# A graph layer on one core: weighting item by item, scores spread in three bfloat16 parts, one-hots of the destinations on ScalarE

### Which function is being tuned?

```python
xn = layernorm(x)
h_all = einsum('nf,rof->rno', xn, W).reshape(r, n, h, d)      # r = h = 8, d = 32
h_src = h_all[edge_type, src]; h_dst = h_all[edge_type, dst]  # 50000 rows each
scores = einsum('ehd,hd->eh', h_src, attn_src) + einsum('ehd,hd->eh', h_dst, attn_dst)
scores = where(scores > 0, scores, 0.2 * scores)
amax = maximum(segment_max(scores, dst), 0.0)
w = exp(scores - amax[dst]);  w = w / (segment_sum(w, dst) + 1e-12)[dst]
gnn = segment_sum(h_src * w[..., None], dst)
# linear attention: k = elu(k) + 1, q = elu(q) + 1
mix = (q @ (k^T v per head)) / (q . sum of k) @ Wproj + bproj
x = x + gnn + mix
x = x + ffn(layernorm(x))      # 8 experts of 1024, the best 2 of each token, GELU
```

### Which lines change?

- VectorE weighs each item in an instruction of its own, 16 of 128x256 a group instead of 4 of 128x1024.
- The one-hots of the destinations are bfloat16 and are built by ScalarE as relu(1 - |d - p|), in two passes, at other places in the order.
- The destination scores are split after the first stage into three bfloat16 parts whose sum they are, and TensorE spreads each block with three bfloat16 matmuls into one sum. GpSimd waits for the last split before its first gather.
- The context of the linear attention takes one matmul a half (the sum of k is a column of ones beside v), in the other orientation, with one transpose at the end.
- SyncE loads no weights of the experts before the last three groups' rows are in.

```diff
+        s_dtab = at(node.lo, NT, R * H)
...
+        s_parts = buf(NT, 3, R * H, dt=BF16)
...
-        ohT = buf(2, G // 2, P)
+        ohT = buf(2, G // 2, P, dt=BF16)
...
+            for n in range(NG - RING, NG):
+                sp.wait_ge(rows_in[n % RING], 16 * G * (n // RING + 1))
...
             sp.wait_ge(q_made, NT)
             for e in range(3):
                 load_w1(e)
...
+            pool.wait_ge(scores_split, 5)
             for n in range(NG):
...
+            for kv in kv_of:
+                step(v.memset(values(kv)[:, :, P:], 1.0))
+            step(v.tensor_scalar(ncol[:], pcol[:, 0:1], -1.0, None, ALU.mult))
...
+            def split_scores(c):
+                dve.wait_ge(stab_copied, 5 * c + 5)
+                raw, parts = s_dtab[:, 5 * c:5 * c + 5], s_parts[:, 5 * c:5 * c + 5]
+                for q in range(3):
+                    step(v.tensor_copy(parts[:, :, q], raw))
+                    step.settle()
+                    if q < 2:
+                        step(v.tensor_tensor(raw, raw, parts[:, :, q], ALU.subtract))
+                        step.settle()
+                dve.sem_inc(scores_split, 1)
...
-            def one_hot(n, half):
-                dve.wait_ge(dl_in[half], 16 * (n + 1))
-                if n:
-                    dve.wait_ge(spread_made, 2 * n + half - 1)
-                v.tensor_scalar(ohT[:, half], dl_b[:, half], pcol[:, 0:1], None, ALU.is_equal).then_inc(ohT_made, 1)
...
-                part = ring[:, place(n, 4 * w):place(n, 4 * w) + 4, :].rearrange("p k (h d) -> p (k h) d", h=H)
-                v.tensor_tensor(part[:, :, 0:DH], part[:, :, 0:DH], part[:, :, DH:].broadcast_to([P, 4 * H, DH]), ALU.mult).then_inc(weighed, 1)
+                for k in range(4):
+                    item = ring[:, place(n, 4 * w + k), :].rearrange("p (h d) -> p h d", h=H)
+                    last = v.tensor_tensor(item[:, :, 0:DH], item[:, :, 0:DH], item[:, :, DH:].broadcast_to([P, H, DH]), ALU.mult)
+                last.then_inc(weighed, 1)
...
-                        step(v.tensor_tensor(ctxT[:, a], psum[:, 5, a * P:(a + 1) * P], bdm[:], ALU.mult))
-                        step(v.tensor_scalar(k_sum[:, a], hmask[:, a], psum[:, 5, D + a:D + a + 1], None, ALU.mult))
+                        lo = a * (P + 2)
+                        step(v.tensor_tensor(ctx_sb[:, a], psum[:, 5, lo:lo + P], bdm[:], ALU.mult))
+                        step(v.tensor_scalar(k_sum[:, a], hmask[:, a], psum[:, 5, lo + P:lo + P + 1], None, ALU.mult))
...
-            one_hot(0, 0)
-            one_hot(0, 1)
+            for c in range(4):
+                split_scores(c)
+            split_scores(4)
...
                     scores_of(n + 1)
-                if far:
-                    one_hot(n + 2, 0)
                 if here:
                     weigh(n, 1)
...
                 mix_b(first)
-                if far:
-                    one_hot(n + 2, 1)
                 if here:
                     weigh(n, 3)
...
+            def spread_one_hot(n, half):
+                act.wait_ge(dl_in[half], 16 * (n + 1))
+                if n:
+                    act.wait_ge(spread_made, 2 * n + half - 1)
+                step(a_.activation(ohT[:, half], dl_b[:, half], ACT.Abs, bias=ncol[:, 0:1]))
+                step.settle()
+                a_.activation(ohT[:, half], ohT[:, half], ACT.Relu, bias=ones[:, 0:1], scale=-1.0).then_inc(ohT_made, 1)
...
                 mix_a(first)
+                if far:
+                    spread_one_hot(n + 2, 0)
                 if here:
                     one_hots(n, 2)
                     copy_slots(n, 1, b[1])
...
                 mix_a(second)
+                if far:
+                    spread_one_hot(n + 2, 1)
                 if near:
                     one_hots(n + 1, 0)
                     act.wait_ge(arg_made, n + 2)
...
-                    last = mm(psum[:, 4, k * R * H:(k + 1) * R * H], ohT[:, half, k],
-                              s_dtab[:, bass.ds(blocks[half * G // 2 + k], 1), :].rearrange("p a s -> p (a s)"))
+                    b = blocks[half * G // 2 + k]
+                    for q in range(3):
+                        last = mm(psum[:, 4, k * R * H:(k + 1) * R * H], ohT[:, half, k],
+                                  s_parts[:, bass.ds(b, 1), q, :].rearrange("p a s -> p (a s)"), q == 0, q == 2)
...
-                        k_a, v_a = kv[0:rows_, a * P:(a + 1) * P], kv[0:rows_, D + a * P:D + (a + 1) * P]
-                        mm(psum[:, 5, a * P:(a + 1) * P], v_a, k_a, False, False, skip_group_check=True)
-                        last = mm(psum[:, 5, D + a:D + a + 1], k_a, ones[0:rows_, 0:1], False, False, skip_group_check=True)
+                        lo = a * (P + 2)
+                        last = mm(psum[:, 5, lo:lo + P + 1], kv[0:rows_, a * P:(a + 1) * P], values(kv)[0:rows_, a],
+                                  False, False, skip_group_check=True)
...
-            pe.wait_ge(stab_copied, NT)
+            pe.wait_ge(scores_split, 5)
```

More of the change, by code:

```diff
@@ L148, in gps_layer @@
         wa_sb = node(KC, 2 * R * H)
+        s_dtab = at(node.lo, NT, R * H)
         wrel_sb = node(R, KC, D)
         buf = Region(C0, 49164)
-        s_dtab = buf(NT, R * H)
+        s_parts = buf(NT, 3, R * H, dt=BF16)
         temps_from = buf.lo
@@ L179, in gps_layer @@
         wp_sb = buf(KC, D)
-        kv_sb = buf(2 * D)
+        kv_sb = buf(2 * D + KC)
         k_pos = buf(D)
-        ctxT = buf(KC, P)
+        ctx_sb = buf(KC, P)
+        ctxT = q_exp = buf(KC, P)
         k_sum = buf(KC, H)
         m_sb = buf(KC, D)
-        q_exp = buf(KC, P)
         q_pos = k_pos.rearrange("p (a n) -> p a n", a=KC)
+        qT_from = buf.lo
         qT = buf(2, KC, P)
+        buf(KC)
         qr = buf(KC, P)
-        kv_of = [kv_sb, qT.rearrange("p q a n -> p (q a n)")]
+        kv_of = [kv_sb, at(qT_from, 2 * D + KC)]
         pos_of = [k_pos, qr.rearrange("p a n -> p (a n)")]
@@ L194, in gps_layer, with values @@
         head_row = buf(D)
+        def values(kv):
+            return kv[:, D:].rearrange("p (a w) -> p a w", a=KC)
         tmp = Region(temps_from, temps_to)
@@ L269, in gps_layer @@
         ndl = sb("ndl", [P, IT])
+        ncol = sb("ncol", [P, 1])
         hmask = sb("hmask", [P, KC, H])
@@ L317, in gps_layer @@
             sem, ("weighed", "oh_made", "sum_made", "sum_added", "slots_copied"))
-        kv_made, kv_taken, kv_ready, ctx_added, ctx_ready, m_made, m_copied = map(
-            sem, ("kv_made", "kv_taken", "kv_ready", "ctx_added", "ctx_ready", "m_made", "m_copied"))
+        kv_made, kv_taken, kv_ready, ctx_added, ctx_ready, ctxT_made, ctxT_copied, m_made, m_copied = map(
+            sem, ("kv_made", "kv_taken", "kv_ready", "ctx_added", "ctx_ready", "ctxT_made", "ctxT_copied", "m_made", "m_copied"))
+        scores_split = sem("scores_split")
         q_made, q_taken, q_ready, den_made, den_ready, invT_made, invT_copied = map(
@@ L871, in mix_a @@
                 if beat == NT:
-                    dve.wait_ge(m_made, 1)
-                    v.tensor_copy(m_sb, psum[:, 7].rearrange("p (a o) -> p a o", a=KC)).then_inc(m_copied, 1)
+                    dve.wait_ge(ctxT_made, 1)
+                    v.tensor_copy(ctxT, psum[:, 7, 0:D].rearrange("p (a n) -> p a n", a=KC)).then_inc(ctxT_copied, 1)
                 t = beat - NT - 1
@@ L895, in mix_b @@
                     for a in range(KC):
-                        step(v.tensor_tensor(ctxT[:, a], psum[:, 5, a * P:(a + 1) * P], bdm[:], ALU.mult))
-                        step(v.tensor_scalar(k_sum[:, a], hmask[:, a], psum[:, 5, D + a:D + a + 1], None, ALU.mult))
+                        lo = a * (P + 2)
+                        step(v.tensor_tensor(ctx_sb[:, a], psum[:, 5, lo:lo + P], bdm[:], ALU.mult))
+                        step(v.tensor_scalar(k_sum[:, a], hmask[:, a], psum[:, 5, lo + P:lo + P + 1], None, ALU.mult))
                     step.settle()
                     dve.sem_inc(ctx_ready, 1)
+                if beat == NT:
+                    dve.wait_ge(m_made, 1)
+                    v.tensor_copy(m_sb, psum[:, 7].rearrange("p (a o) -> p a o", a=KC)).then_inc(m_copied, 1)
                 t = beat - NT - 1
@@ L1307, in mix_a @@
                     a_.activation(kv[:, 0:D], psum[:, 7, 0:D], ACT.Exp)
-                    a_.copy(kv[:, D:], psum[:, 7, D:]).then_inc(kv_taken, 1)
+                    a_.copy(values(kv)[:, :, 0:P], psum[:, 7, D:].rearrange("p (a e) -> p a e", a=KC)).then_inc(kv_taken, 1)
                 t = beat - NT - 1
@@ L1327, in _ @@
             act.wait_ge(lag_clear, 1)
+            spread_one_hot(0, 0)
+            spread_one_hot(0, 1)
             for beat in range(EARLY):
@@ L1332, in _ @@
             for n in range(-1, NG):
-                here, near = n >= 0, n + 1 < NG
+                here, near, far = n >= 0, n + 1 < NG, n + 2 < NG
                 first, second = beats(n)
@@ L1524, in mix_a @@
                     for a in range(KC):
```

(15 more changed lines are left out.)

### What did one profiled run look like?

How to read it: one execution, slowest core, us unless ns; L and a number is a source line. 1 busy time by engine, 2 the same in 40 slices (tenths; PEclk the granted TensorE clock), 3 DMA queues, 4 the chain that set the end, 5 groups by cost and what they waited for, 6 DMA issues and landing times.

```text
span 1393.7 us, 23169 instructions
## 1 busy us (share of the span) xinstructions
PE 1259.8 (90%) x7070; PEld 994.2 (71%) x7071; DVE 718.4 (52%) x1684; ACT 595.9 (43%) x1551; POOL 590.6 (42%) x538
## 2 busy tenths in 40 slices
PE   8999999899999899999998746792999999999996
PEld 6444444577776677777776526792999999999995
DVE  5831101478778778778887667601333333333331
ACT  2333332266666565656666444500333333333331
POOL 0000005777777777777777400265122222222222
PEclk9999998899999999999999875555999999999998
DMA  6323444444544444444455339222122222222221
GB/s 235 156 125 137 152 190 155 132 128 131 137 133 132 136 129 128 130 125 133 130 140 167 117 121 360 98 88 90 23 38 38 35 37 34 38 38 36 36 35 23
DMA packets 69720, 154.96 MB, mean 111 GB/s; under 512 B 14845, under 2 KB 41845, under 8 KB 64143
## 3 DMA queue, kind: packets, MB, share of 16 engines
q0 software_dynamic: 30816, 70.11, 21.3%
q1 hardware_dynamic: 38832, 83.92, 17.0%
HBM read 108.03 MB, written 45.95 MB: 110 GB/s over the span
## 4 chain that ended last, share of the span: by engine, by line
PE 47%; POOL 33%; issue 11%; DVE 4%; DMA 3%; ACT 1%; SPq 1%; DVEq 0%; ACTq 0%; POOLq 0%
PE psum L1408 45%; POOL arena L550 29%; POOL expert_rows L565 2%; POOL expert_rows L560 2%; PE psum L1630 1%; PE psum L1670 1%; DMA expert_rows<-arena 1%; DMA arena<-node_rows,idx_i 1%; DMA group_first<-arena 1%; DVE arena L988 1%; DVE arena L984 1%; PE psum L1416 0%; DMA node_rows<-arena 0%; DMA arena<-in_x 0%; DVE arena L855 0%
## 5 line engine op out<-in xcount | busy, mean ns | idle before, releaser
L1408 PE MATMUL psum<-arena 128*128 128x128 f32 (+7 forms) x6411 | 1195.9, 337 | 41.6 <-DVE arena L855 21.9
L1408 PEld LDWEIGHTS psum<-arena 128*128 128x128 f32 (+1 forms) x6411 | 924.6, 197 | 270.4 <-issue 177.9
L550 POOL DMA_INDIRECT arena<-node_rows,idx_i x416 | 434.5, 1045 | 138.3 <-issue 126.1
L574 POOL DMA_INDIRECT out<-arena x56 | 97.7, 1745 | 323.4 <-DVE arena L1210 285.0
L1391 ACT ACTIVATE arena<-psum,arena 128x128 f32<-128x128 f32 x448 | 126.7, 372 | 197.8 <-PE psum L1408 197.7
L1298 ACT COPY arena<-psum 128x792 f32 x104 | 85.2, 819 | 153.8 <-PE psum L1408 153.7
L1207 DVE TENSOR_TENSOR arena<-psum,arena 128x256 f32<-128x256 f32 x56 | 23.8, 425 | 220.4 <-PE psum L1408 220.4
L1292 ACT ACTIVATE arena<-iota_r,ndl 128x128 f32<-128x128 f32 x416 | 132.3, 394 | 0.8 <-issue 0.8
L845 DVE TENSOR_TENSOR arena<-arena 128x1024 f32<-128x1024 f32 x104 | 126.5, 1216 | 2.0 <-ACT arena L1361 2.0
L1257 ACT COPY arena<-psum 128x512 f32<-128x512 f32 x100 | 58.4, 588 | 116.7 <-PE psum L1408 116.7
L1199 DVE TENSOR_SCALAR arena<-arena 128x1024 f32 x112 | 79.7, 754 | 44.6 <-PE psum L1408 26.6
(11 more groups left out here) (232 smaller groups left out, 714.0 us busy)
## 6 DMA issues: line engine op xcount, KB each, us to landing
node_rows<-arena SPq DMA_DIRECT2D x24, 1056.0 KB, 3.9
arena<-in_w SPq DMA_DIRECT2D x16, 1024.0 KB, 9.6
arena<-local_destinations SPq DMA_DIRECT2D x52, 256.0 KB, 3.3
arena<-expert_rows SPq DMA_DIRECT2D x56, 130.0 KB, 2.1
arena<-node_rows,idx_i POOLq DMA_INDIRECT x416
arena<-item_runs SPq DMA_DIRECT2D x26, 128.0 KB
out<-arena SPq DMA_DIRECT2D x1, 3072.0 KB
arena<-in_x SPq DMA_DIRECT2D x4, 640.0 KB, 15.0
```

The costliest lines, as they stand in the source:

```text
L550: g.indirect_dma_start(out=ring[:, place(n, k), :], out_offset=None, in_=h_tab, in_offset=bass.IndirectOffsetOnAxis(ap=idx_i[:, i:i + 1], ...
L574: g.indirect_dma_start(out=out, out_offset=bass.IndirectOffsetOnAxis(ap=tok_u[:, par:par + 1], axis=0), in_=y_out[:, par], in_offset=None, ...
L1408: return t_.matmul(o, lhsT, rhs, start=first, stop=last, **kw)
```

### What were the times without the change?

| what | value |
| --- | --- |
| median of 3 runs | 1392.9 us (1385.52 to 1394.65) |
| the profiled execution's own time, its span | 1395.49 us, 1393.7 us |
| PE busy | 1259.8 us, 90% |
| DVE, ACT, POOL busy | 718.4, 595.9, 590.6 us |
| chain that ended last | PE 47%, POOL 33%, issue 11%, DVE 4%, DMA 3% |
| of it the gathers, L550 | 29% |
| weighting, L845, 104 of 128x1024 | 1216 ns each |
| one-hots of destinations, L830, 52 of 128x1024 | 753 ns each |
| ScalarE's Abs, L1292, 128x128 | 394 ns each |
| ScalarE's Relu, L1294, 128x512 | 722 ns each |
| DVE, ACT, POOL busy from 500 to 600 us | 79.83, 59.49, 77.76 us |
| granted TensorE clock over the span | 0.921 |

### Did it help?

The edit cost 22.8% of the run time.

The changed kernel takes 1707.9 us (median; 1706.25 to 1709.14) against 1390.1 us for the kernel before beside it: the ratio is 1.228, 95% interval 1.223 to 1.232. The profiled execution took 1709.14 us, its span is 1707.3 us.

What follows compares the result with a forecast made beforehand. The prediction took the kernel, where the change acts, as bound by GpSimd's 416 row gathers, 1.25 us apart at best. From 1393 us it took 18 off for gathers, added 4 for ScalarE and took 2 off for W1: 1377 us, range 1355 to 1400.

Steps and rivals of the forecast that it cites:

- what is given back by ScalarE: In ScalarE's groups: building the one-hots adds 4.6 us to 13 in a group of about 22; taken as 4 us lost.
- near 3.7 us either way: On TensorE: spreading in three bfloat16 parts, 48 short matmuls for 16, takes near 3.7 us, as before.
- Gathers stretched by VectorE: On GpSimd: gathers held by VectorE instructions cost 0.8 us a group after the change against 1.5, 18 us less in all.
- The rival named for the slower side: In ScalarE's order: the late exponential sets the pace, 22 us for each of 26 groups, about 1404 us; slower had chance 0.15.
- hidden splits: Before the first gather: the splits of the scores hide behind the last stores; no time was put on them.
- later loads of W1: In the weight loads: W1's loads no longer meet the gathers, 2 us less.
- halved context matmuls: On TensorE: context matmuls halve in number, worth 0.4 us a beat off a path that isn't binding.

### Why was the prediction wrong?

The forecast was 1377 us, in a range of 1355 to 1400; the kernel took 1707.9 us, 23% more than before. The main cause is that ScalarE's one-hots of the destinations come right before TensorE needs them and right after a thing that ScalarE itself awaits from TensorE. TensorE therefore stands still 3.1 to 3.3 us twice a group, 160 us in all, and runs slower behind each wait, which costs about as much again. With these one-hots put on ScalarE alone, at the same places, and nothing else of the change, the kernel took 1699.6 us against 1391.7 us; with them alone put back on VectorE it took 1381.6 us; with the same ScalarE instructions moved ahead of two copies at which ScalarE idles, 1410.7 us.

Point by point:

- **The step that failed: what is given back by ScalarE.** It was priced at 4 us for the whole kernel: four passes of 1.16 us a group, of which only those ahead of the exponential of the weights were followed. Their length was right (1157 and 1148 ns). Missed was the other consumer, the spreading on TensorE. In the order of the two engines a cycle stands there: TensorE's key and value matmuls, ScalarE's three readings of them, Abs, Relu, TensorE's spreading, with nothing for TensorE to do in between. VectorE had built the same one-hots off that cycle, and in the kernel before TensorE waited 1.2 us for them in all. In the changed kernel it waited 160.2 us for them, in 51 waits of 3.1 us on average. With the same instructions placed earlier it waited 4.9 us.
- **What a wait on TensorE brings with it.** The forecast had no term for it, and it is the other half of the loss. In the edge stage, which grew by 311 us, the waits are 157.5 us, the matmuls of the sums took 327.9 us for 244.4 and the spreading 171.9 us for 102.1. The 83.5 us on the sums are put down to the low clock: they are the same 416 matmuls in both kernels (two records each), the granted clock fell to 1.2 GHz behind the waits (0.74 over the stage for 0.96), and a window of sums took about 4 us there for 2.4. The 70 us on the spreading go with addresses held in registers: behind a wait 24 and 4 more matmuls take 4.35 us; with the address fixed (the choice of the block left out) they take 1.4 us, the spreading of the stage 58.3 us, and the kernel 1568.4 us. A group is 33.6 us in the changed kernel, 28.4 us with fixed addresses and 21.4 us before. The Trainium skill, on the page TensorE: Matmul & The Clock Gate, Part 1, says that a monitor sets TensorE's clock by how busy it has been lately; the trace agrees in kind, for the fall to 0.5 comes after a stretch in which TensorE stood still for 3.34 us and then issued only 5 matmuls in 0.5 us.
- **The spreading itself "near 3.7 us either way".** The forecast took this for a group, in fp32 or in three bfloat16 parts. It held without the wait: with the one-hots on VectorE the 24 matmuls of half a group took 1.8 us on average (90.0 us for 1222 of them), 3.5 us a group. Behind the wait they took 3.3 us a half. But the fp32 spreading behind the same wait took 163.9 us over the stage, near the 171.9 us of the bfloat16 one, so the three parts are not the cause.
- **Gathers stretched by VectorE: the mechanism held, its worth in time was about half.** The forecast was 18 us of shorter gathers, all of it gained. The gathers did get shorter, by 26 us in the changed kernel (408.1 us for 434.5). The weighting alone, on the kernel before, took 13 us off them and brought 9.9 us (1382.9 us against 1392.8); with the one-hots on VectorE and all else changed it was 21 us off, and no more gained (1381.6 us). The step that missed is that every microsecond counts: GpSimd's share of the chain that ended last fell from 33% to 5% with the first 10 us, and TensorE's rose from 47% to 77%. In the changed kernel GpSimd waited 328 us for the ring, so the gain could not show at all. The sum itself was loose: its rule, L x L / 2.5 for a hold of length L, gives 2.8 us a group for the four weightings of 1.22 us and two one-hots of 0.75 us of the kernel before, where 1.5 us was measured, and only the new lengths were put through it. The Trainium skill, on the page SBUF — State Buffer, "SBUF: two separate sides", has VectorE and GpSimd share a pair of ports that one instruction holds to its end; a VectorE instruction with two inputs in SBUF is among those that take it, against an instruction of GpSimd that reads SBUF. By that rule, taking the gather with its indices in SBUF for such a one, shorter instructions mean shorter holds, and the trace agrees: a gather of 1.58 us beside a weighting of 1.22 us, one of 1.14 us beside four weightings of 0.42 us; the longest gather of all was 1.95 us before and 1.21 us in the changed kernel.
- **The rival named for the slower side,** that a late exponential sets the pace at 22 us a group and 1404 us, was the wrong wait. ScalarE idled 75 us ahead of the exponential in the changed kernel, not 6. It came from asking who is late on ScalarE instead of who waits for the moved work.
- The hidden splits, the later loads of W1 (put down at 2 us) and the halved context matmuls brought no visible loss or gain: with all of them and the one-hots on VectorE the kernel took 1381.6 us, with the weighting alone 1382.9 us. What each is worth was not tried.

### What carries over to other kernels?

Before moving work to an engine that seems to have room, write down for each moved instruction what it waits for in its new order and who waits for it, and look for a cycle between two engines; the place cost 297 us here and the load at most some 29 us. On a busy TensorE price a wait above its length: here up to 6.7 us of waiting a group became 12 us. Long VectorE instructions beside a stream of GpSimd gathers are worth cutting into short ones while the gathers set the pace, for a gain of 0.8% here.

### What did the runs show of the hardware that was not expected?

Matmuls whose address is in a register came at two rates. Behind a wait they were slow. In two stretches of 0.5 us of the spreading, at a clock of 1.00, the changed kernel issued 5 in each:

```profile
508.70:509.20 0.50, 0.50 (x5) 1.00 0.82 219
509.20:509.70 0.50, 0.50 (x5) 1.00 0.55 123
```

and the kernel with the one-hots on VectorE issued 17 and 13:

```profile
550.40:550.90 0.50, 0.50 (x17) 1.00 0.61 221
550.90:551.40 0.50, 0.50 (x13) 1.00 0.52 156
```

The kernel with ScalarE's one-hots placed earlier had both rates: 19 in one stretch (549.5 to 550.0 us), and 5 in this one, where TensorE had not stood still at all ahead of the spreading:

```profile
560.90:561.40 0.50, 0.50 (x5) 1.00 0.79 161
```

So the slow rate came behind every wait that was looked at, but a wait is not needed for it; what decides was not found. On average 24 such matmuls took 3.3 us in the changed kernel, 2.1 us with ScalarE's one-hots earlier and 1.8 us with them on VectorE, and 1.1 us with fixed addresses.

Keeping TensorE busy with other matmuls for 2.84 us of the 3.5 us did not hold the clock at 2.4 GHz through the thin stretch behind it: the sums of the stage took 318.3 us, for 327.9 without the filler and 244.4 before, and the kernel 1691.3 us for 1707.9. The wait of 3 us without the thin stretch (fixed addresses, clock 0.76 to 0.86) and the thin stretch with most of the wait filled (0.80 to 0.90) each brought the clock down in most half groups. A thin stretch with no wait at all did not: with ScalarE's one-hots earlier the clock stayed at 1.00 from 557.9 to 562.8 us and the sums behind took 3.26 us. With the one-hots back on VectorE it stayed at 1.00 from 500 to 700 us.
